# Self attention of a two-layer transformer block: loops unrolled, scores and maximum units in strict turn, finish in three parts

## What was changed

The loop over groups of heads is unrolled, and all waits are on constants. Every key tile now has four scores and four units in strict turn, and then the value product of the tile before; the ones product of a direct tile follows its value product with nothing between, the sum of the added tiles comes behind the value product in tile 3, and the turning of the maxima stands between the scores and the value product of tile 12. The turned row is copied by ScalarE (`copy_row`) and no longer by VectorE; it is numbered four units later. The finish is in three parts in tiles 4, 7 and 10: a 32x32 block transpose of the sums out of PSUM, a reciprocal of 16 columns with a transpose that spreads it, and the multiplication. The exponentials have six buffers, not four, and the direct tiles are 6, 9, 11, 13 and 15, not 2, 5, 8, 11 and 14.

```diff
-    GROUPS = HEADS // GROUP
-    QBUF, PBUF = 4, 4
+    ALL_STEPS = STEPS * HEADS // GROUP
+    QBUF, PBUF = 4, 6
     UNITS = TILES * GROUP * CHUNKS
-    ALL_UNITS = UNITS + 1
+    PER_STEP = UNITS + 1
     UB, SB = 3, 3
     UNIT_BANKS, SCORE_BANKS, O_BANK, L_BANK = 0, UB, UB + SB, UB + SB + 1
-    DIRECT = (2, 5, 8, 11, 14)
+    DIRECT = (6, 9, 11, 13, 15)
     ADDED = [kt for kt in range(KT) if kt not in DIRECT]
     ADDS = len(ADDED) - 1
-    NO_UNITS, TURN_AT = 2, 12
-    SLOTS = [(0 if kt == NO_UNITS else 4) + (kt - 1 in DIRECT) for kt in range(KT)]
-    EARLY = ALL_UNITS - sum(SLOTS[:TURN_AT + 1])
-    assert sum(SLOTS) == ALL_UNITS
-    SUMS_AT = sum(SLOTS[:NO_UNITS])
+    TURN_AT = 12
+    EARLY = (KT - TURN_AT) * GROUP
+    TURN_LAG = GROUP
+    COPY_AT, SUM_AT, SPLIT_AT, SPREAD_AT, SCALE_AT = 1, 3, 4, 7, 10
+    BLOCKS = DH
...
+        def units_in(s, kt):
+            first = EARLY + kt * GROUP
+            ahead, first = (1, first) if kt < TURN_AT else (2, first - UNITS)
+            return [(s + ahead, u) for u in range(first, first + GROUP)] if s + ahead < ALL_STEPS else []
+        def number(s, u):
+            n = s * PER_STEP + u
+            if u == UNITS:
+                return n + TURN_LAG if s + 1 < ALL_STEPS else n
+            return n - 1 if s > 0 and u < TURN_LAG else n
...
-            def body(it, last_group):
-                pending = (-1, KT - 1) if before(it, 0) else None
-                for q in range(STEPS):
-                    todo = iter(units_of(q, last_group))
-                    def units(n):
-                        for _ in range(n):
-                            step, u = next(todo, (0, None))
-                            if u is not None:
-                                unit(it, step, u)
-                    pe.wait_ge(rows_loaded[q % QBUF].sem, rows_loaded[q % QBUF].at(it, 32 * (q // QBUF + 1)))
-                    for kt in range(KT):
-                        one = 0 if kt == NO_UNITS else 1
-                        units(one)
-                        scores(it, q, kt, 0)
-                        scores(it, q, kt, 1)
-                        units(one)
-                        scores(it, q, kt, 2)
-                        units(one)
-                        if pending is not None:
-                            pv(it, *pending, units)
-                        scores(it, q, kt, 3)
-                        if kt == NO_UNITS - 1 and before(it, q):
-                            sum_added(it, q - 1)
-                        units(one)
-                        pending = (q, kt)
...
+            def turn(s):
+                n = number(s, UNITS)
+                past(pe, unit_emptied, n - UB + 1)
+                pe.wait_ge(max_made, s + 1)
+                for t in range(TILES):
+                    last = pe.transpose(psum[0:GROUP, UNIT_BANKS + n % UB, t * P:(t + 1) * P],
+                                        neg_max[s % 2][:, t * GROUP:(t + 1) * GROUP], ident[:])
+                last.then_inc(unit_filled, 1)
...
+            def weigh(s, kt):
+                (it, b), g = place(s), s * KT + kt
                 if kt == 0:
+                    past(pe, o_copied, s)
+                    pe.wait_ge(v_loaded[b], 16 * (it + 1))
+                pe.wait_ge(exped, GROUP * (g + 1))
                 for h in range(GROUP):
                     last = pe.matmul(psum[h * DH:(h + 1) * DH, O_BANK, :], vt[b][:, kt, h * DH:(h + 1) * DH],
+                                     probs[g % PBUF][:, h, :], start=(kt == 0), stop=(kt == KT - 1))
                 if kt in DIRECT:
                     if kt == DIRECT[0]:
+                        past(pe, inv_steps, 3 * s - 2)
                     for h in range(GROUP):
                         last = pe.matmul(psum[h * DH:(h + 1) * DH, L_BANK, :], ones[:],
+                                         probs[g % PBUF][:, h, :], start=(kt == DIRECT[0]), stop=False)
+                last.then_inc(pv_done, 1)
...
+            for u in range(UNITS):
+                unit(0, u)
+            for u in range(TURN_LAG):
+                unit(1, u)
+            turn(0)
+            for u in range(TURN_LAG, EARLY):
+                unit(1, u)
+            for s in range(ALL_STEPS):
+                pe.wait_ge(rows_loaded[s % QBUF], 32 * (s // QBUF + 1))
+                for kt in range(KT):
+                    todo = units_in(s, kt)
+                    for h in range(GROUP):
+                        score(s, kt, h)
+                        if todo:
+                            unit(*todo[h])
+                    if kt == TURN_AT and s + 1 < ALL_STEPS:
+                        turn(s + 1)
+                    if kt > 0:
+                        weigh(s, kt - 1)
+                    elif s > 0:
+                        weigh(s - 1, KT - 1)
+                    if kt == SUM_AT and s > 0:
+                        sum_added(s - 1)
+            weigh(ALL_STEPS - 1, KT - 1)
+            sum_added(ALL_STEPS - 1)
...
+            def copy_row(s):
+                n = number(s, UNITS)
+                act.wait_ge(unit_filled, n + 1)
+                act.activation(row_hi[s % 2][:], psum[0:GROUP, UNIT_BANKS + n % UB, :], ACT.Copy).then_inc(row_hi_made, 1)
...
+            copy_row(0)
+            for s in range(ALL_STEPS):
+                for kt in range(KT):
+                    g = s * KT + kt
+                    past(act, pv_done, g - PBUF + 1)
+                    if g >= PBUF and (g - PBUF) % KT in ADDED:
+                        step, which = (g - PBUF) // KT, ADDED.index((g - PBUF) % KT)
+                        act.wait_ge(adds, step * ADDS + max(which, 1))
+                    for h in range(GROUP):
+                        n = GROUP * g + h
+                        act.wait_ge(scored, n + 1)
+                        act.activation(probs[g % PBUF][:, h, :], psum[:, SCORE_BANKS + n % SB, :],
+                                       ACT.Exp, scale=SCALE).then_inc(exped, 1)
+                        if kt == COPY_AT and h == 0 and s > 0:
+                            copy_o(s - 1)
+                    if kt == TURN_AT and s + 1 < ALL_STEPS:
+                        copy_row(s + 1)
...
-            def finish_o(it, q):
-                it, q = at_step(it, q)
-                i = q % 2
-                dve.wait_ge(l_done.sem, l_done.at(it, q + 1))
-                dve.reciprocal(inv[i][:], psum[:, L_BANK, :]).then_inc(inv_made.sem, 1)
-                dve.wait_ge(inv_made.sem, inv_made.at(it, q + 1))
-                dve.wait_ge(o_copied.sem, o_copied.at(it, q + 1))
-                dve.tensor_tensor(o_sb[i][:], o_sb[i][:], inv[i][:], ALU.mult).then_inc(o_made.sem, 1)
...
+            def join_max(s):
+                dve.wait_ge(unit_emptied, s * PER_STEP + UNITS)
+                dve.tensor_reduce(neg_max[s % 2][:], part_max[s % 2][:], AX.X, ALU.max, negate=True).then_inc(max_made, 1)
+            def row_rest(s):
+                n = number(s, UNITS)
+                dve.wait_ge(row_hi_made, s + 1)
+                dve.tensor_tensor(row_lo[s % 2][:], psum[0:GROUP, UNIT_BANKS + n % UB, :], row_hi[s % 2][:].bitcast(F32),
+                                  ALU.subtract).then_inc(rows_made, 1)
+                dve.wait_ge(rows_made, s + 1)
+                dve.sem_inc(unit_emptied, 1)
+            def split_sums(s):
+                dve.wait_ge(l_done, s + 1)
+                dve.transpose(lT[:], psum[:, L_BANK, :]).then_inc(inv_steps, 1)
+            def spread(s):
+                dve.wait_ge(inv_steps, 3 * s + 1)
+                dve.reciprocal(invT[:], lT[:].rearrange("p (b r) -> p b r", r=BLOCKS)[:, :, 0]).then_inc(inv_steps, 1)
+                dve.wait_ge(inv_steps, 3 * s + 2)
+                dve.transpose(inv[:].rearrange("p (b r) -> p b r", r=BLOCKS),
+                              invT[:].unsqueeze(2).to_broadcast([P, CHUNK // BLOCKS, BLOCKS])).then_inc(inv_steps, 1)
+            def scale_o(s):
+                dve.wait_ge(inv_steps, 3 * s + 3)
+                dve.wait_ge(o_copied, s + 1)
+                dve.tensor_tensor(o_sb[s % 2][:], o_sb[s % 2][:], inv[:], ALU.mult).then_inc(o_made, 1)
+            for u in range(UNITS):
+                unit(0, u)
+            join_max(0)
+            for u in range(TURN_LAG):
+                unit(1, u)
+            row_rest(0)
+            for u in range(TURN_LAG, EARLY):
+                unit(1, u)
+            for s in range(ALL_STEPS):
+                for kt in range(KT):
+                    for a, u in units_in(s, kt):
+                        unit(a, u)
+                    if s + 1 < ALL_STEPS:
+                        if kt == TURN_AT - 1:
+                            join_max(s + 1)
+                        if kt == TURN_AT:
+                            row_rest(s + 1)
+                    if s > 0:
+                        if kt == SPLIT_AT:
+                            split_sums(s - 1)
+                        if kt == SPREAD_AT:
+                            spread(s - 1)
```

(172 more changed lines are left out.)

97 lines of the change are left out of this document (16 added, 81 removed).

## The program it belongs to

```python
D = 512; H = 16; DF = 4 * D

def _mha(q, k, v, wq, wk, wv, wo):
    q = q @ wq.T; k = k @ wk.T; v = v @ wv.T
    qh = q.reshape(b, lq, H, -1).transpose(0, 2, 1, 3)   # kh, vh alike
    scores = jnp.einsum('bhqd,bhkd->bhqk', qh, kh) / jnp.sqrt(jnp.float32(dh))
    attn = jax.nn.softmax(scores, axis=-1)
    o = jnp.einsum('bhqk,bhkd->bhqd', attn, vh)
    return o.transpose(0, 2, 1, 3).reshape(b, lq, -1) @ wo.T

q = _ln(q, g_sa, b_sa)
q = q + _mha(q, q, q, sa_wq, sa_wk, sa_wv, sa_wo)     # the part concerned: softmax(q k) v
...
```

## Baseline

| what | value |
|---|---|
| time, median of 3 runs | 4083.26 us (4082.93 to 4085.75) |
| the profiled execution | 4080.43 us, span 4078.6 us |
| TensorE matmul busy | 3742.3 us, 92% |
| VectorE busy | 2546.5 us, 62% |
| ScalarE busy | 1657.9 us, 41% |
| GpSimd busy | 1793.7 us, 44% |
| addition of one tile on GpSimd, mean | 4590 ns |
| mean granted clock of TensorE | 0.967 of full speed |

### Profiler output for the unedited kernel

One profiled execution on the slowest core, in us unless ns is written; L12 is line 12 of the kernel. 1 busy time (PEld: TensorE's weight loads), 2 busy tenths in 40 slices (PEclk: granted clock), 3 DMA queues, 4 the chain that ended last, 5 costly groups with the idle time before them and its releaser, 6 DMA issues. The chain is left out here.

```text
span 4078.6 us, 57872 instructions
## 1 busy us (share of the span) xinstructions
PE 3742.3 (92%) x20224; PEld 2370.8 (58%) x20224; DVE 2546.5 (62%) x3817; ACT 1657.9 (41%) x2873; POOL 1793.7 (44%) x493
## 2 busy tenths in 40 slices
PE   7997999999999999999999488897799999968887
PEld 6883444444444444444443367675688888856665
DVE  5546777777777777777773465664634344236666
ACT  2111656565655566556666133333211111114343
POOL 0002887787777777777788021211100001003333
PEclk9995999999999999999999699999899999989999
DMA  5545002020200202020000311110201000030111
GB/s 206 212 187 115 19 14 63 22 60 22 56 22 20 55 22 63 19 55 22 22 12 6 120 42 42 51 41 28 105 21 42 21 21 21 11 126 32 53 60 42
DMA packets 115702, 221.49 MB, mean 54 GB/s; under 512 B 5725, under 2 KB 22109, under 8 KB 112402
## 3 DMA queue, kind: packets, MB, share of 16 engines
q1 hardware_dynamic: 110962, 209.59, 16.7%
q10 hardware_dynamic: 4512, 8.91, 0.6%
HBM read 134.08 MB, written 83.89 MB: 53 GB/s over the span
## 5 line engine op out<-in xcount | busy, mean ns | idle before, releaser
L765 DVE TENSOR_REDUCE b_part_max<-b_psum 128x1 f32<-128x512 f32 x2048 | 1282.1, 683 | 397.0 <-PE b_psum L629 391.7
L545 POOL TENSOR_TENSOR b_added<-b_added,b_probs 128x2048 f32<-128x2048 f32 x288 | 1321.9, 4590 | 337.4 <-ACT b_probs L732 327.2
L732 ACT ACTIVATE b_probs<-b_psum 128x512 f32<-128x512 f32 x2048 | 1108.9, 599 | 824.3 <-PE b_psum L669 793.2
L629 PE MATMUL b_psum<-b_k_stack,b_q_stack 96*128 96x512 f32 x2048 | 790.9, 425 | 69.3 <-DMA b_k_stack<-k_hi_scratch 27.6
L669 PE MATMUL b_psum<-b_q_stack,b_k_stack 98*128 98x512 f32 x2048 | 777.2, 424 | 4.5 <-ACT b_probs L732 4.5
L669 PEld LDWEIGHTS b_psum<-b_q_stack,b_k_stack 98*128 98x128 f32 x2048 | 386.6, 190 | 514.8 <-ACT b_probs L732 316.6
L629 PEld LDWEIGHTS b_psum<-b_k_stack,b_q_stack 96*128 96x128 f32 x2048 | 394.3, 193 | 322.1 <-DVE b_part_max L765 181.0
L680 PE MATMUL b_psum<-b_probs,b_v 128*32 128x512 f32 x4096 | 547.2, 606 | 0.7 <-ACT b_probs L732 0.7
L1617 ACT ACTIVATE m_relu<-m_psum,m_b 128x512 f32<-128x512 f32 x128 | 88.3, 690 | 545.5 <-PE m_psum L114 539.0
L1676 DVE CAST m_hidden_hi<-m_relu 128x512 fp32r<-128x512 f32 x128 | 54.5, 425 | 348.4 <-ACT m_relu L1617 348.4
L1530 POOL TENSOR_TENSOR m_rstd<-m_veps,minus_half 128x4 f32<-128x4 f32 x8 | 11.5, 1442 | 571.3 <-DVE m_veps L1645 571.3
(11 more groups left out here) (207 smaller groups left out, 5232.4 us busy)
## 6 DMA issues: line engine op xcount, KB each, us to landing
b_q_stack<-q_hi_scratch SPq DMA_DIRECT2D x64, 256.0 KB, 4.2
b_k_stack<-k_hi_scratch SPq DMA_DIRECT2D x16, 1024.0 KB, 13.5
a_xin<-x ACTq DMA_DIRECT2D x8, 1024.0 KB, 9.1
xn_scratch<-a_xn SPq DMA_DIRECT2D x8, 1024.0 KB, 6.1
q_hi_scratch<-a_qThi SPq DMA_DIRECT2D x8, 1024.0 KB, 4.0
q_lo_scratch<-a_qTlo SPq DMA_DIRECT2D x8, 1024.0 KB, 6.1
k_hi_scratch<-a_kThi SPq DMA_DIRECT2D x8, 1024.0 KB, 4.2
k_lo_scratch<-a_kTlo SPq DMA_DIRECT2D x8, 1024.0 KB, 9.3
```

Of the source, the lines that this page charges most:

```text
L545: pool.tensor_tensor(total, first_term, probs[n % PBUF][:], ALU.add).then_inc(adds.sem, 1)
L629: last = pe.matmul(psum[:, bank, :], qst[q % QBUF][0:STACK, h, t * P:(t + 1) * P], kst[b][0:STACK, h, c * 512:(c + 1) * 512], start=True, ...
L732: act.activation(probs[n % PBUF][:, h, :], psum[:, SCORE_BANKS + (GROUP * n + h) % SB, :], ACT.Exp, scale=SCALE).then_inc(exped.sem, 1)
L765: dve.tensor_reduce(part_max[i][:, u // CHUNKS, u % CHUNKS:u % CHUNKS + 1], psum[:, bank, :], AX.X, ALU.max).then_inc(unit_emptied.sem, 1)
```

## Measured

Run time went up by 0.6%.

The changed kernel takes 4103.4 us (median of 14 runs, 4097.4 to 4130.16), the kernel before 4083.18 us (14 runs, 4080.31 to 4086.78). The ratio is 1.006 with a 95% interval of 1.0048 to 1.0072: slower by 20 us, and outside the range of 3985 to 4032 us. The profiled execution has a span of 4097.4 us at a mean granted TensorE clock of 0.950; before it was 4078.6 us at 0.967.

A forecast was written before the change was run, and what follows sets the result against it. The prediction took TensorE's nearly gapless matmuls to bound the stage. From 4083 us it took 41 us of waits and 45 us of kind changes, added 3 us for new short waits, and forecast 4000 us, range 3985 to 4032.

The forecast's parts named there:

- Each part of the finish takes 0.7 to 1 us and mostly falls in a longer tile: VectorE's three-part finish: each part estimated at 0.7 to 1 us, mostly in a tile made 1.0 us longer by a ones product.
- the 3 us kept for new short waits: Allowance of 3 us added to the forecast time for new short waits after the change.
- Most of 41 us of waits goes: TensorE's waits for unit banks (26.2 us) and the turned maxima's bank (14.8 us) mostly vanish with the new finish and ScalarE copy.
- Seven excursions fewer in a step, 0.20 us each, 45 us: TensorE's switches into 128x32 products fall from 23 to 16 a step, saving 0.20 us each over 32 steps: 45 us.
- The way to slower that I named: Unit banks freed 0.3 us late in each of 512 tiles add 154 us, giving about 4150 us; slower had chance 0.04.

## Looking back

### Why the prediction was wrong

The forecast was 4000 us, faster by 83 us; the kernel takes 4103.4 us, slower by 20.

**The main cause.** The multiplication of the finished output by the reciprocals, on VectorE, takes 4.25 us in the changed kernel where it took 0.69, because it reads two SBUF tiles and comes while a GpSimd addition of 4.6 us is running: in 31 of the 32 steps it is held so, and each time it ends 0.55 us after an addition. The maxima behind it on VectorE, which free the PSUM banks for TensorE's next maximum units, are late; TensorE stands 2.0 to 2.5 us for a unit bank in 30 of the 32 steps, and around most of these stands (23 of the 29 between 400 and 2150 us) its clock falls from 2.4 to 1.2 GHz for some us. With the multiplication moved one step later, to a tile in which GpSimd is idle, and nothing left out, the kernel took 3967.65 us: this one placing costs about 136 us. The traces give two parts for it. The waits of the units are 67.6 us over the whole changed kernel and none with it moved. The mean clock is 0.950 in a span of 4097.4 us and 0.967 in 3963.6 us; if all of the missing clock was time at half speed, that is 410 and 262 us of it, and half of the difference is lost, 74 us. Together 142 us, a little more than was measured; the half of the missing clock is an estimate, the rest is read. The clock also goes with the wider scatter of the changed kernel: its runs lie between 4097.4 us at a mean clock of 0.951 and 4130.16 us at 0.941.

**That it is GpSimd's addition** was shown by changing one thing at a time. With the multiplication left out the kernel took 3964.62 us. An instruction of the same size with one SBUF input in the same place took 0.70 us (3964.52 us in all). The multiplication itself in the same place took 0.68 us with three additions left out (3960.25 us), and 4.69 us with only two left out, when the next addition began 0.4 us ahead of it (4124.56 us). The Trainium skill, page "SBUF — State Buffer", section "Who interferes with whom", has the rule: a VectorE instruction with two SBUF inputs and a GpSimd instruction that reads SBUF share an interface, and the later one waits until the earlier one is done. The traces agree, with the 0.55 us between the two recorded ends beside it. The kernel before had the same multiplication and was never held, 691 ns in all 32 steps: it followed a reciprocal of 3.35 us that reads PSUM alone, and in 30 of the steps it began 0.05 to 0.08 us after an addition had ended. That it was free there was a matter of that margin, which the rows of TensorE and VectorE do not show.

**"Each part of the finish takes 0.7 to 1 us and mostly falls in a longer tile"** is the step that failed, and with it the 3 us kept for new short waits. The finish is what VectorE does with a step's output: its parts were to cost TensorE next to nothing. The two transposes (0.71 us each) and the reciprocal of 16 columns (0.24 us) came as estimated or shorter; the multiplication took 4.25 us, and the waits behind it 67.6 us and as much again in clock, where 3 us were kept. I priced it by how many columns it has and looked only at what VectorE and TensorE do in its tile. What else reads SBUF at that moment was not asked, though the timeline of GpSimd in the kernel before would have shown that 10 additions of 4.6 us fill 46 of the 58 us of a step and that the old place lay at the start of a gap.

**"Most of 41 us of waits goes"** was right in its mechanism: before, TensorE stood 41.0 us for the banks of the units, behind the long reciprocal and the turned row. In the kernel with the multiplication moved no unit waits for its bank between 400 us and the end of the stage.

**"Seven excursions fewer in a step, 0.20 us each, 45 us"** was right in kind and too small. An excursion is a change of TensorE from scores and units to the 128x32 products and back. The traces have 729 of them before and 512 after, 217 fewer. With 122 put back, by a unit between the value product and the ones product, the kernel took 39.6 us more, 0.32 us each, so the 217 are worth about 70 us (an estimate, as if all cost the same). I had counted only the dearer unit in between (0.43 instead of 0.23 us); a value product followed at once by a ones product also takes 0.88 us to the next start and not 0.99. The sum 41 + 70 = 111 us fits what the kernel with the multiplication moved gained, 112 us. So the change holds a gain greater than forecast, and one instruction in the wrong tile gives back more than all of it. This term was mis-sized by 25 us: with the multiplication well placed the kernel lies at 3967.65 us, below the range of 3985 to 4032 us, and not in it.

**The way to slower that I named**, a unit bank freed 0.3 us late in each of 512 tiles, had the right queue and the wrong size and reason: 2.2 us in one tile of 16. That its 154 us come near the 136 us measured is chance. That a stand of TensorE costs again in clock was not in the sum.

### What to carry to other kernels

When an instruction of VectorE with two SBUF inputs is moved, look first at what GpSimd runs at the new place: it can be held for as long as the longest GpSimd instruction, and here that was six times its own duration. Ask also by how much the old place was free: here the addition before it had ended less than 0.1 us earlier. Price a stand of a dense TensorE stream at more than its length, since here stands of 2.2 us cost about as much again in clock. And a duration read in a trace holds for the company it was measured in; if an experiment is to take that company away, check in its trace that it did.

### What the runs showed of the hardware

A stand of 2.1 to 2.5 us in an otherwise full stream of matmuls can drop the granted clock from 2.4 to 1.2 GHz. It did around 23 of 29 such stands in the changed kernel, and the length alone does not tell which: with the stand of 2.29 us it fell for 7 us (two windows of 5 us at 0.67 and 0.64, which is 3.3 and 3.6 us at half speed), and with the 2.20 us one step earlier it did not; the windows around that one have 1.00. The kernel before has 0.83 us once a step at the full clock, and four stands of 1.26 to 1.63 us: with one of 1.54 us (at 1246 us) came a fall, 0.69 in that window; with the other of 1.54 us (1716 us), the 1.63 us (779 us) and the 1.26 us (1318 us) the windows have 1.00.

A block of eight 128x32 float32 matmul instructions, four heads, costs 0.88 us if another such block follows and 0.97 to 1.00 us if a 98- or 96-row score or unit does. The last matmul ahead of a block has 0.32 to 0.33 us to the next start, and the first behind it 0.33 to 0.34, where neighbours otherwise have 0.23; in all an isolated block cost 0.32 us more than one joined to another (39.6 us for 122 of them). The Trainium skill, page "TensorEngine Tiling (Array Packing)", section "Key Properties", says that a change of the tiling mode drains TensorE; these rows fit that and give the change a price. They do not show a drain as such: in kernel.py the scores and units have float32r operands and the products float32, and no run parts that change from the change of the tiling.

A VectorE instruction held by a GpSimd addition shows as a long instruction and not as idle time. It ends 0.55 us after the GpSimd instruction, less than the 0.68 us that it takes alone: so in all 31 held ones of the changed kernel, whether they began 0.6 us or 2.9 us after the addition.
